# Four stacked graph layers on one core: two of the edge stages summed with features on the partitions

## The chip, the core and the metric

One core of one Trainium2 chip runs the whole kernel in one launch. The metric is the device time of an execution in microseconds (us), taken as the median of three executions. TensorE (PE in the rows, PEld its weight loads), VectorE (DVE), ScalarE (ACT) and GpSimd (POOL) each work through their own queue in order and wait for each other through semaphores; SyncE (SP) issues most DMAs.

## What is computed

Four graph layers follow each other on 50,000 nodes with 128 features and 12,500 edges (`dst` sorted). Each is added to its input and normalized over the features. Layers 2 and 4 are the ones that matter here:

```python
# layer 2: two graph convolutions with self loops, dinv = 1/sqrt(degree)
out = x @ W;  agg[n] = sum over edges (s -> n) of out[s] * dinv[s] * dinv[n];  return agg + b     # 128 -> 256, relu, -> 128
# layer 3: four attention heads (128 -> 4 x 32), softmax over the edges of a node, elu
# layer 4: relational convolution, twice, with 10 relations
mean[n, r] = mean of x[s] over the edges (s -> n) of relation r
h = relu(einsum('nrd,rdo->no', mean, w_rel1) + x @ root1 + b1)
h2 =     einsum('nrd,rdo->no', mean_of_h, w_rel2) + h @ root2 + b2
x = layernorm(x + layer(x))                                   # after each of the four layers
```

## The kernel before

Nodes without an edge need only dense work (groups of 512 rows). Nodes with edges are worked on in edge order: the edges fill T = 98 tiles of 128 slots, and each edge slot carries the row of its target node. A *dense* plan (`LastLayers`) of small pieces ("slots", four to a group of 512 rows) is interleaved with the edge stages: `over_all_tiles` runs step k of a stage and then the few dense slots that `places` gives to that step. Within a step, the order of the code is the order of each engine's queue. `at(k, lag)` is the tile that an operation with that lag works on in step k; `UNROLL` = 4 tiles are a *pass*.

A sum over the edges of a node inside a tile is a matmul with the 0/1 table `same` (128x128, loaded per pass, 256 KB). Where a node's edges began in an earlier tile, a second matmul with the table `link` adds the last row of the tile before (`whole` of tile t-1), so that each tile waits for the one before it. `link` is zero but for one row, which is loaded (2 KB per pass); GpSimd clears the three buffers first (L1099). `sum_to_here` (L1154, L1157) is this pair of matmuls.

The three stages that the change touches, in the order in which they run:

- `hidden_rows` (layer 2, first convolution's inner sums). GpSimd gathers a tile of `Z1` by an indirect DMA into one of five buffers (L829); PE sums it (L1154, L1157) into one PSUM bank; ACT copies it out as `whole` (L1482); DVE adds the node's own row times `dinv` as `mid` (L1515) and scales by `dinv` as `inner` (L1508), both with one value per partition; PE transposes `inner` (L1455), ACT copies it out as `innerT` (L1494); PE multiplies by W1 (L1461), ACT applies ReLU (L1488), PE multiplies by W2 (L1471); DVE scales (L1502), adds a bias (L1510) and the result (L1521). Dense pieces beside it: among others L448, L256, L251 on PE, L486, L491, L283 on DVE and the multiplication `o` on GpSimd (L497).
- `gat_rows` (layer 3's sums and, at its end, the product of the new rows with `root1` for layer 4). Per tile: PE transposes the row tile (L1789), ACT copies it (L1818), PE multiplies by `root1` (L1794), DVE adds the bias from `b_root1_rows` (L1864); SP stores `x_root` per pass.
- `relation_rows` with `hidden=True` (layer 4's first convolution). Per tile: PE transposes the gathered rows (L1985), multiplies them with ten relation matrices in three matmuls of 256, 512 and 512 columns (L1977, `multiply(k, 0..2)`); ACT begins two accumulators (L2023), DVE adds eight more products (L2065), GpSimd joins the two accumulators (L1942); PE sums with `same` (L1993) and `link` (L1995), ACT copies `whole` (L2036), DVE adds the node's `root` row as `pre` (L2084), ACT applies ReLU into `R` (L2016), PE transposes `R` (L2006), ACT copies `hT` (L2041), PE multiplies by `root2` (L2002) and DVE adds (L2074). It is called a second time with `hidden=False`; that stage stays as it was. No dense work is left beside these two.

## Time and profile before

| | |
|---|---|
| median of 3 executions | 2266.57 us (2264.99 to 2267.72) |
| the profiled execution | 2262.74 us, of which the span from first to last instruction is 2260.2 us |
| busy, share of the span | PE 89%, DVE 79%, ACT 65%, POOL 62% |
| mean granted TensorE clock | 0.957 |

The three touched stages lie at about 820 to 1037 us, 1461 to 1622 us and 1634 to 1938 us of the span. A busy share of the whole span says little, because stages differ in what limits them; the shares are read stage by stage below. Matmuls of a queue overlap in the records (a row gives 0.39 us for two instructions that are 0.22 us apart), so costs on PE are taken from start to start, not from durations.

### The profile page before, as it was taken

How to read it: one execution, taken by the hardware profiler on the slowest of the kernel's cores; microseconds unless marked ns; L12 is line 12 of the kernel's file. 1: busy time of each engine (PE TensorE's matmuls, PEld its weight loads, DVE VectorE, ACT ScalarE, POOL GpSimd, SP SyncE). 2: the span in 40 equal slices, each digit the busy share in tenths (PEclk: the TensorE clock that was granted, in tenths of full speed). 3: DMA queues.
4: the chain of work that ended last, by engine and by line, in shares of the span. 5: the costliest groups of instructions: out<-in, count | busy, mean ns of one | idle time of the engine just before them, and what ended most of it. 6: DMA issues, size and time to landing. Idle time of an engine off the chain costs nothing. (4 is left out here: it accounts for less than half of the span.)

```text
span 2260.2 us, 49652 instructions
## 1 busy us (share of the span) xinstructions
PE 2005.3 (89%) x12267; PEld 1557.5 (69%) x12267; DVE 1795.4 (79%) x5771; ACT 1469.8 (65%) x4784; POOL 1390.3 (62%) x1681
## 2 busy tenths in 40 slices
PE   4999999999778859997777998688699999799995
PEld 3888788888666649996666997477566666455552
DVE  4767899999759958885785886599688888698885
ACT  1778777778669957775666887389644444355553
POOL 2554888888337865554885764244365565478886
PEclk9999999999989969998999999799899999899997
DMA  7676788777545545655786554456523332212221
GB/s 133 224 236 209 265 263 264 263 262 261 168 159 183 174 143 168 191 179 169 236 259 190 179 189 155 127 179 219 189 69 87 87 91 80 61 55 63 67 66 37
DMA packets 289322, 372.91 MB, mean 165 GB/s; under 512 B 58598, under 2 KB 142321, under 8 KB 289044
## 3 DMA queue, kind: packets, MB, share of 16 engines
q1 hardware_dynamic: 251426, 319.08, 44.2%
q0 software_dynamic: 25088, 50.17, 7.9%
q10 hardware_dynamic: 12530, 0.50, 0.4%
q8 instruction: 108, 1.77, 0.3%
q14 instruction: 170, 1.39, 0.2%
HBM read 165.12 MB, written 205.75 MB: 164 GB/s over the span
## 5 line engine op out<-in xcount | busy, mean ns | idle before, releaser
L2065 DVE SCALAR_TENSOR_TENSOR phase_added<-phase_p_w,relation,phase_added 128x128 f32<-128x128 f32 x1176 | 338.1, 344 | 11.5 <-PE phase_p_w L1977 8.7
L1977 PE MATMUL phase_p_w<-w_rel,phase_rowsT 128*128 128x512 f32 (+1 forms) x588 | 255.1, 527 | 0.4 <-ACT phase_rowsT L2031 0.4
L1977 PE MATMUL phase_p_w<-w_rel2c,phase_rowsT 128*128 128x512 f32 (+1 forms) x588 | 240.0, 527 | 0.4 <-ACT phase_rowsT L2031 0.4
L262 ACT ACTIVATE phase_sq<-phase_y 128x512 f32<-128x512 f32 x294 | 181.2, 631 | 86.3 <-DVE phase_y L395 82.9
L497 POOL TENSOR_TENSOR phase_o<-phase_y,phase_r 128x512 f32<-128x512 f32 x98 | 104.9, 1070 | 196.8 <-DVE phase_r L288 104.9
L829 POOL DMA_INDIRECT phase_rows<-H,src_row x196 | 191.9, 979 | 54.5 <-issue 39.0
L829 POOL DMA_INDIRECT phase_rows<-X,src_row x196 | 187.3, 955 | 60.5 <-PE phase_p_T L1659 36.0
L325 PEld LDWEIGHTS phase_p_h<-W2c,phase_g 128*128 128x128 f32 x1568 | 192.8, 199 | 33.0 <-issue 33.0
L408 POOL TENSOR_TENSOR phase_x<-phase_y,phase_r 128x512 f32<-128x512 f32 x98 | 104.5, 1066 | 176.0 <-DVE phase_r L288 175.1
L325 PE MATMUL phase_p_h<-W2c,phase_g 128*128 128x128 f32 x1568 | 199.2, 283 | 13.6 <-DVE phase_y L386 13.5
L332 PE MATMUL phase_p_g<-phase_x1T,W 128*128 128x512 f32 x392 | 204.1, 602 | 3.3 <-ACT phase_x1T L272 2.0
L283 DVE TENSOR_REDUCE phase_ss<-phase_sq 128x4 f32<-128x512 f32 x294 | 198.8, 676 | 9.5 <-ACT phase_sq L262 8.1
L2065 DVE SCALAR_TENSOR_TENSOR phase_added<-phase_p_w,relation,phase_begun 128x128 f32<-128x128 f32 x392 | 119.5, 347 | 83.9 <-PE phase_p_w L1977 83.0
L1942 POOL TENSOR_TENSOR phase_joined<-phase_added 128x128 f32<-128x128 f32 x196 | 90.7, 463 | 130.7 <-DVE phase_added L2065 127.3
L2023 ACT ACTIVATE phase_begun<-phase_p_w,relation 128x128 f32<-128x128 f32 x392 | 122.4, 363 | 73.4 <-PE phase_p_w L1977 73.3
L277 ACT ACTIVATE phase_g<-phase_p_g,b_W 128x512 f32<-128x512 f32 x196 | 133.3, 680 | 49.4 <-PE phase_p_g L332 48.8
L1993 PEld LDWEIGHTS phase_p_sum<-phase_joined,phase_same 128*128 128x128 f32 x392 | 68.2, 189 | 118.0 <-POOL phase_joined L1942 62.7
L256 PEld LDWEIGHTS phase_p_y<-Wsc,phase_xT 128*128 128x128 f32 x784 | 106.0, 197 | 59.8 <-issue 58.0
L2036 ACT COPY phase_whole<-phase_p_sum 128x128 f32<-128x128 f32 x196 | 52.0, 265 | 137.4 <-PE phase_p_sum L1995 136.5
L350 ACT ACTIVATE phase_x<-phase_y,phase_r 128x128 f32<-128x128 f32 x392 | 136.2, 400 | 6.6 <-PEq L848 6.6
L1977 PEld LDWEIGHTS phase_p_w<-w_rel2c,phase_rowsT 128*128 128x128 f32 x588 | 97.9, 193 | 56.5 <-issue 48.6
L829 POOL DMA_INDIRECT phase_rows<-Z,src_row x98 | 93.5, 954 | 69.7 <-PE phase_p_sum L1157 64.7
...
## 6 DMA issues: line engine op xcount, KB each, us to landing
H<-phase_h SPq DMA_DIRECT2D x196, 256.0 KB, 3.2
X<-phase_x SPq DMA_DIRECT2D x196, 256.0 KB, 4.3
...
```

Source lines behind the costliest of these rows:

```text
L256: last = self.nc.tensor.matmul(self.P[bank][:, t, :], self.buf(lhsT, g)[:, t, :], self.W[weight][:, :], start=True, stop=True)
L262: act.activation(self.buf(dst, g)[:, :, :], self.buf(src, g)[:, :, :], ACT.Square).then_inc(self.S[dst], 1)
L277: act.activation(self.buf(dst, g)[:, :, :], self.P[bank][:, :, :], ACT.Relu, bias=bias).then_inc(self.S[dst], 1)
L283: self.nc.vector.tensor_reduce(self.buf(dst, g)[:, :], self.buf(src, g)[:, :, :], AX.X, ALU.add).then_inc(self.S[dst], 1)
L325: last = self.nc.tensor.matmul(self.P["p_h2"][:, t, :], self.buf(f"g{k}", g)[:, t, :], self.W["W2c"][:, k, :], start=(k == 0), stop=(k == 1))
L332: self.nc.tensor.matmul(self.P[f"p_g{k}"][:, :, :], self.W["W1"][:, k * F:(k + 1) * F], self.buf("x1T", g)[:, :, :], start=True, stop=True ...
L350: act.activation(self.buf("x2", g)[:, t, :], self.buf("y2", g)[:, t, :], ACT.Copy, scale=self.buf("r2", g)[:, t:t + 1]).then_inc(self.S["x ...
L497: pool.tensor_tensor(self.buf("o", g)[:, :, :], self.buf("y4", g)[:, :, :], over_rows(self.buf("r4", g)), ALU.mult).then_inc(self.S["o"], 1)
L829: pool.indirect_dma_start(out=out[t % GATHERS][:, :], out_offset=None, in_=table, in_offset=bass.IndirectOffsetOnAxis(ap=index, axis=0)).t ...
L1977: nc.tensor.matmul(p_w[(PARTS * (t % UNROLL) + n) % BANKS][:, 0:b - a, :], rowsT[v][:, :], w[:, a:b, :], start=True, stop=True).then_inc(s ...
L2023: act.activation(begun[v][:, r, :], p_w[PARTS * (t % UNROLL) % BANKS][:, r, :], ACT.Copy, scale=plane(D["relation"], t, PAIR + r, PAIR + r ...
L2065: nc.vector.scalar_tensor_tensor(out=added[v][r % 2][:, :], in0=p_w[(PARTS * (t % UNROLL) + n) % BANKS][:, r % RG, :], scalar=plane(D["rel ...
```

## The change

The two edge stages now compute their sums transposed: the gathered (or joined) rows become the stationary operand and `same` the moving one, so that features lie on the partitions and edge slots run along the free axis. The `link` matmul goes: DVE adds `link` (the row of marks, now loaded to all 128 partitions, 256 KB per pass) times the last column of the tile before, in the instruction that takes the sum out of PSUM. `link` needs no clearing any more.

In `hidden_rows`, `dinv` now varies along the free axis. It is transposed once, stored to DRAM and loaded back per pass to all partitions (`scale`, 256 KB per pass). PE transposes the node's own row from `R` (already times `dinv`) in place of `inner`; DVE adds it to `whole` as `mid`; GpSimd multiplies `mid` by `scale` and gives `innerT` directly. In `gat_rows` the product with `root1` is computed transposed for a pass at once, with ACT adding the bias per partition, so that `x_root` is stored transposed. In `relation_rows` (hidden) the sum with `root` moves to GpSimd, ReLU gives `hT` directly, and PE transposes back to give `R`; `multiply(k, 2)` is now ahead of the sum.

```diff
@@ class TileLoads: load (spread=True)
+            marks = self.marks[tiles:tiles + count, :].rearrange("t e -> (t e)")
+            sp.dma_start(self.link_[n][:, 0:count, :].rearrange("p t e -> p (t e)"), row_vector(marks)).then_inc(self.s[f"tables_loaded{n}"], 16)
@@ def hidden_rows
-    STEPS = T + 17
+    STEPS = T + 15
-        loads = TileLoads(nc, m, io, s, "summed")
+        loads = TileLoads(nc, m, io, s, "whole_full", spread=True)
             def _(pool):
                 m.clear_ended(pool)
-                loads.clear(pool)
...
+                    if (t := at(k, 6)) is not None:
+                        j, v = t // UNROLL, t % 2
+                        pool.wait_ge(s["mid_full"], t + 1)
+                        pool.wait_ge(s[f"scales_loaded{j % LOADS}"], 16 * (j // LOADS + 1))
+                        wait(pool, s["g_multiplied"], t - 1)
+                        pool.tensor_tensor(innerT[v][:, :], mid[v][:, :], scale[j % LOADS][:, t % UNROLL, :], ALU.mult).then_inc(s["innerT_full"], 1)
             def _(pe):
-                        nc.tensor.transpose(p_T[v][:, 0:F], inner[v][:, :], W["ident"][:, :]).then_inc(s["inner_transposed"], 1)
+                    if (t := at(k, 5)) is not None:
+                        wait(pe, s["mid_full"], t)
+                        nc.tensor.transpose(p_T[:, 0:F], plane(D["R"], t, 0, F), W["ident"][:, :]).then_inc(s["self_transposed"], 1)
...
-                        sum_to_here(pe, nc, p_sum, loads, rows_[t % GATHERS][:, :], whole, F, s, t)
+                        loads.ready(pe, t)
+                        wait(pe, s["whole_full"], t - 1)
+                        nc.tensor.matmul(p_sum[t % 2][:, 0:F], rows_[t % GATHERS][:, :], loads.same(t), start=True, stop=True).then_inc(s["summed"], 1)
             def _(act):
-                        act.copy(whole[v][:, :], p_sum[0][:, 0:F]).then_inc(s["whole_full"], 1)
-                        act.copy(innerT[v][:, :], p_T[v][:, 0:F]).then_inc(s["innerT_full"], 1)
             def _(dve):
+                            nc.vector.scalar_tensor_tensor(out=whole[v][:, :], in0=loads.link(t), scalar=whole[1 - v][:, F - 1:F], in1=p_sum[v][:, 0:F],
+                                                           op0=ALU.mult, op1=ALU.add).then_inc(s["whole_full"], 1)
-                        nc.vector.tensor_scalar(inner[v][:, :], mid[v][:, :], column(D["dinv"], t), None, ALU.mult).then_inc(s["inner_full"], 1)
-                        nc.vector.scalar_tensor_tensor(out=mid[v][:, :], in0=plane(D["Y"], t, 0, F), scalar=column(D["dinv"], t), in1=whole[v][:, :],
-                                                       op0=ALU.mult, op1=ALU.add).then_inc(s["mid_full"], 1)
+                        nc.vector.tensor_tensor(mid[v][:, :], p_T[:, 0:F], whole[v][:, :], ALU.add).then_inc(s["mid_full"], 1)
             def _(sp):
+                    if k == 1:
+                        sp.wait_ge(s["scales_full"], 1)
+                        sp.dma_start(io["dinv_rows"], scale_rows[:, :]).then_inc(s["scales_stored"], 16)
+                        sp.wait_ge(s["scales_stored"], 16)
+                    if k % UNROLL == 2 and k // UNROLL < PASSES:
+                        j, n = k // UNROLL, tiles_in(k // UNROLL)
+                        wait(sp, s["innerT_full"], UNROLL * (j - LOADS + 1))
+                        sp.dma_start(scale[j % LOADS][:, 0:n, :].rearrange("p t e -> p (t e)"),
+                                     row_vector(io["dinv_rows"][UNROLL * j:UNROLL * j + n, :].rearrange("t e -> (t e)"))).then_inc(s[f"scales_loaded{j % LOADS}"], 16)
@@ def gat_rows
-                        nc.tensor.matmul(p_root[v][:, 0:F], x3T[v][:, :], W["root1"][:, :], start=True, stop=True).then_inc(s["root_multiplied"], 1)
+                    if (t := at(k, 22)) is not None and ends_pass(t):
+                        nc.tensor.matmul(p_root[j % 2][:, 0:(b - a) * F], W["root1"][:, :], x3T[j % 2][:, 0:b - a, :],
+                                         start=True, stop=True).then_inc(s["root_multiplied"], 1)
+                    if (t := at(k, 23)) is not None and ends_pass(t):
+                        act.activation(D["R"][:, a:b, :].rearrange("p t f -> p (t f)"), p_root[j % 2][:, 0:(b - a) * F], ACT.Identity,
+                                       bias=W["b_root1"][:, :]).then_inc(s["root_full"], 1)
-                        act.copy(x3T[v][:, :], p_T[v][:, 0:F]).then_inc(s["x3T_full"], 1)
+                        act.copy(x3T[j % 2][:, 0:b - a, :].rearrange("p t f -> p (t f)"), p_T[j % 2][:, 0:(b - a) * F]).then_inc(s["x3T_full"], 1)
-                        nc.vector.tensor_tensor(plane(D["R"], t, 0, F), p_root[t % 2][:, 0:F], W["b_root1_rows"][:, :], ALU.add).then_inc(s["root_full"], 1)
@@ def relation_rows (hidden)
+                        if (t := at(k, 5)) is not None:
+                            pool.tensor_tensor(pre[v][:, :], whole[v][:, :], root[u][:, :], ALU.add).then_inc(s["pre_full"], 1)
+                    if hidden:
+                        multiply(k, 2)
+                            nc.tensor.matmul(p_sum[:, 0:F], joined[v][:, :], loads.same(t), start=True, stop=True).then_inc(s["summed"], 1)
-                        nc.tensor.transpose(p_hT[:, 0:F], plane(D["R"], t, 0, F), W["ident"][:, :]).then_inc(s["h_transposed"], 1)
+                        nc.tensor.transpose(p_h[:, 0:F], hT[v][:, :], W["ident"][:, :]).then_inc(s["h_transposed"], 1)
-                        act.activation(plane(D["R"], t, 0, F), pre[v][:, :], ACT.Relu).then_inc(s["h_full"], 1)
+                        act.activation(hT[v][:, :], pre[v][:, :], ACT.Relu).then_inc(s["hT_full"], 1)
-                        act.copy(hT[v][:, :], p_hT[:, 0:F]).then_inc(s["hT_full"], 1)
+                        act.copy(plane(D["R"], t, 0, F), p_h[:, 0:F]).then_inc(s["h_full"], 1)
+                            nc.vector.scalar_tensor_tensor(out=whole[v][:, :], in0=loads.link(t), scalar=whole[1 - v][:, F - 1:F], in1=p,
+                                                           op0=ALU.mult, op1=ALU.add).then_inc(s["whole_full"], 1)
-                            nc.vector.tensor_tensor(pre[v][:, :], whole[v][:, :], root[u][:, :], ALU.add).then_inc(s["pre_full"], 1)
```

In the middle of `hidden_rows`, PE's queue held before, for one tile and a dense piece:

```order
L1455 MATMUL phase_p_T<-ident,phase_inner 128x128
L1461 MATMUL phase_p_g<-phase_innerT,W 128x128 x2
L1154 MATMUL phase_p_sum<-phase_rows,phase_same 128x128
L1157 MATMUL phase_p_sum<-phase_whole,phase_link 128x128
L1471 MATMUL phase_p_out<-W2c,phase_gT 128x128 x2
```

and holds now, in the same place (`R` is the node's own row, `p_sum` the sums in PSUM):

```order
L1465 MATMUL phase_p_T<-ident,R 128x128
L1474 MATMUL phase_p_g<-phase_innerT,W 128x128 x2
L1480 MATMUL phase_p_sum<-phase_same,phase_rows 128x128
L1486 MATMUL phase_p_out<-W2c,phase_gT 128x128 x2
L256 MATMUL phase_p_hT<-root2c,phase_hT 128x128 x4
```

One matmul of a tile is gone, and the transposition has another source. GpSimd's queue in the same stage, which before held runs of four or five gathers between two `o`, holds now:

```order
L828 DMA phase_rows<-Z,src_row 128x128
L1454 TENSOR_TENSOR phase_innerT<-phase_mid,phase_scale 128x128
L828 DMA phase_rows<-Z,src_row 128x128
L1454 TENSOR_TENSOR phase_innerT<-phase_mid,phase_scale 128x128
L497 TENSOR_TENSOR phase_o<-phase_y_0,phase_r_1 128x512
```

A multiplication stands behind every gather. In the first relation stage (`p_w` the products with the relation matrices), PE's queue held for one tile before:

```order
L1977 MATMUL phase_p_w<-w_rel,phase_rowsT 128x256
L1985 MATMUL phase_p_T<-ident,phase_rows 128x128
L1977 MATMUL phase_p_w<-w_rel,phase_rowsT 128x512
L1993 MATMUL phase_p_sum<-phase_joined,phase_same 128x128
L1995 MATMUL phase_p_sum<-phase_whole,phase_link 128x128
L1977 MATMUL phase_p_w<-w_rel,phase_rowsT 128x512
L2002 MATMUL phase_p_out<-root2c,phase_hT 128x128
L2006 MATMUL phase_p_hT<-ident,R 128x128
```

and holds now:

```order
L2011 MATMUL phase_p_w<-w_rel,phase_rowsT 128x256
L2019 MATMUL phase_p_T<-ident,phase_rows 128x128
L2011 MATMUL phase_p_w<-w_rel,phase_rowsT 128x512 x2
L2029 MATMUL phase_p_sum<-phase_same,phase_joined 128x128
L2042 MATMUL phase_p_out<-root2c,phase_hT 128x128
L2044 MATMUL phase_p_h<-ident,phase_hT 128x128
```

The second 512-column matmul moved ahead of the sum, and the `link` matmul is gone.

## Rows read from the trace of the kernel before

**Rows 1.** Windows: busy us by engine (instructions), granted clock, DMA share, GB/s
```profile
core 0: us, PE busy (x) PEld busy (x) DVE busy (x) ACT busy (x) POOL busy (x), PEclk, DMA share, GB/s
840.00:1030.00 190.00, 189.50 (x1575) 177.63 (x1573) 158.93 (x542) 142.35 (x473) 100.79 (x104) 1.00 0.57 175
1060.00:1200.00 140.00, 110.71 (x756) 89.16 (x754) 112.32 (x249) 90.29 (x246) 112.85 (x112) 1.00 0.80 247
1500.00:1600.00 100.00, 90.58 (x655) 78.42 (x654) 97.14 (x353) 92.10 (x332) 40.91 (x74) 1.00 0.64 205
1650.00:1925.00 275.00, 275.00 (x1267) 179.34 (x1267) 237.84 (x905) 134.24 (x544) 163.41 (x271) 1.00 0.31 85
```

**Rows 2.** Timeline of PE in `hidden_rows`: start us, us, engine, line, operation
```profile
943.33 0.39 PE L1154 MATMUL phase_p_sum<-phase_rows,phase_same 128*128 128x128 f32 x2
943.56 0.39 PE L1157 MATMUL phase_p_sum<-phase_whole,phase_link 128*128 128x128 f32 x2
943.78 0.61 PE L1471 MATMUL phase_p_out<-W2c,phase_gT 128*128 128x128 f32 x4
```

**Rows 3.** Line L1461, 98 tiles: duration ns min/median/max, first and last start
```profile
L1461 PE MATMUL phase_p_g<-phase_innerT,W x392: 273/276/422, 834.6 to 1031.8; 128*128 128x128 f32 x196
```

**Rows 4.** Lines by form, 840 to 1030 us: GpSimd (xcount | busy us, mean ns | idle)
```profile
L829 POOL DMA_INDIRECT phase_rows<-Z,src_row x85 | 81.2, 955 | 63.1 <-PE phase_p_sum L1157 59.8 <-issue 0.9
L497 POOL TENSOR_TENSOR phase_o<-phase_y,phase_r 128x512 f32<-128x512 f32 x19 | 19.8, 1040 | 23.2 <-DVE phase_r L288 23.2
```

**Rows 5.** Timeline of GpSimd in the second relation stage
```profile
2102.47 1.02 POOL L1951 DMA_INDIRECT out<-Y,dst_write  x1 [0.17 <-issue]
2103.79 0.96 POOL L829 DMA_INDIRECT phase_rows<-H,src_row  x1 [0.30 <-ACT Y L2047]
2104.77 0.47 POOL L1942 TENSOR_TENSOR phase_joined<-phase_added 128x128 f32<-128x128 f32 x1
2105.41 1.02 POOL L1951 DMA_INDIRECT out<-Y,dst_write  x1 [0.17 <-issue]
```

**Rows 6.** Source lines of DVE in `hidden_rows`: ns min/median/max, first and last start
```profile
L1508 DVE TENSOR_SCALAR phase_inner<-phase_mid,dinv x98: 275/408/1626, 826.4 to 1026.0; 128x128 f32<-128x128 f32 x98
L1510 DVE TENSOR_TENSOR Y<-Y,b2c x98: 276/288/323, 826.6 to 1026.8; 128x128 f32<-128x128 f32 x98
L1515 DVE SCALAR_TENSOR_TENSOR phase_mid<-Y,dinv,phase_whole x98: 337/347/354, 826.0 to 1025.0; 128x128 f32<-128x128 f32 x98
```

**Rows 7.** Waits in `output_rows`, 1060 to 1200 us: us in total, times, longest
```profile
PEld phase_p_sum L1154 <- DMA phase_rows<-H,src_row: 42.8, 43, 2.3
```

**Rows 8.** Lines by form in `gat_rows`, 1500 to 1600 us
```profile
L1864 DVE TENSOR_TENSOR R<-phase_p_root,b_root_rows 128x128 f32<-128x128 f32 x68 | 18.6, 273 | 0.0
```

**Rows 9.** Timeline of ACT and then DVE in `gat_rows`
```profile
1540.27 0.67 ACT L277 ACTIVATE phase_hT<-phase_p_hT,b_root 128x512 f32<-128x512 f32 x1
1540.84 0.26 ACT L1804 COPY phase_whole<-phase_p_sum 128x132 f32<-128x132 f32 x1
1540.99 0.28 ACT L1818 COPY phase_x3T<-phase_p_T 128x128 f32<-128x128 f32 x1
1541.14 0.51 ACT L1247 ACTIVATE Y<-Y,phase_norm_offset,phase_norm_factor 128x128 f32<-128x128 f32 x1
...
1540.56 0.28 DVE L1864 TENSOR_TENSOR R<-phase_p_root,b_root_rows 128x128 f32<-128x128 f32 x1
1540.75 0.16 DVE L1241 SCALAR_TENSOR_TENSOR phase_norm_offset<-phase_norm_moments_kept,phase_norm_factor 128x4 f32<-128x4 f32 x1
```

**Rows 10.** Timeline of PE in the first relation stage, one tile to the next
```profile
1802.74 0.39 PE L1995 MATMUL phase_p_sum<-phase_whole,phase_link 128*128 128x128 f32 x2
1802.96 1.02 PE L1977 MATMUL phase_p_w<-w_rel,phase_rowsT 128*128 128x512 f32 x2
...
1805.78 0.39 PE L1995 MATMUL phase_p_sum<-phase_whole,phase_link 128*128 128x128 f32 x2
```

**Rows 11.** Waits in the first relation stage, 1650 to 1925 us
```profile
POOL phase_joined L1942 <- DVE phase_added L2065: 98.4, 91, 2.2
DVE phase_added L2065 <- PE phase_p_w L1977: 37.2, 91, 0.4
```

**Rows 12.** Lines by form in the first relation stage, 1650 to 1925 us
```profile
L1946 POOL TENSOR_TENSOR Y<-Y,b4c 128x128 f32<-128x128 f32 x91 | 41.5, 456 | 0.0
L2084 DVE TENSOR_TENSOR phase_pre<-phase_whole,phase_root 128x128 f32<-128x128 f32 x90 | 25.4, 283 | 0.0
```

**Rows 13.** Timeline of GpSimd at the start of `hidden_rows`
```profile
819.21 1.45 POOL L1099 MEMSET phase_link<- 128x512 f32 x3 [4.61 <-POOLq L1306]
820.81 0.99 POOL L829 DMA_INDIRECT phase_rows<-Z,src_row  x1 [0.16 <-issue]
```

160 lines of the change are left out of this document (87 added, 73 removed).

## The prediction, made before the changed kernel ran

> **What bounds the kernel now.** I read the windows by stage first, since the change touches three stages and each has its own limit. In `hidden_rows` and in the first relation stage PE is busy for 189.5 of 190 us and for 275 of 275 us, at a granted clock of 1.00, which is the upper of its two levels (2.4 GHz) [rows 1]. In `gat_rows` DVE is busy for 97.1 of 100 us and ACT for 92.1, while PE has 90.6 [rows 1]. So a matmul taken out is worth its full time in the first and third of these stages, until the next engine is full; in `gat_rows` only what leaves DVE counts, as far as ACT lets it.
>
> Then the timelines, for prices. On PE I take start to start. In `hidden_rows` the `same` matmul starts at 943.33, the `link` matmul at 943.56, the next one at 943.78: 0.22 to 0.23 us each [rows 2]. In the first relation stage `link` is followed by the next matmul after 0.22 us as well, and a whole tile takes 1805.78 - 1802.74 = 3.04 us [rows 10]. In `hidden_rows` the first `p_g` starts at 834.6 and the last at 1031.8, so 97 steps take 197.2 us, 2.03 us each [rows 3].
>
> **`hidden_rows`, PE.** One matmul of 0.22 us leaves each tile; the transposition stays and only reads another tile, at the same price. A step needs 2.03 - 0.22 = 1.81 us; since the same 105 dense slots now fall on 113 steps and not 115, I count 1.82. If PE stays the limit, 0.21 x 97 = 20.4 us are won. Who is next? Three candidates.
>
> GpSimd. Today a gather takes 0.955 us, and GpSimd waits 59.8 us for PE beside 85 gathers: it has room [rows 4]. Behind each gather now comes a multiplication of 128x128. Its price is not shown for this line; the nearest is GpSimd's addition of the same form, 0.456 us [rows 12]. It follows a gather with 0.02 us between (2103.79 + 0.96 to 2104.77), and a DMA follows it with 0.17 us [rows 5]. That makes 0.96 + 0.02 + 0.46 + 0.17 = 1.61 us. The dense `o` of 1.04 us comes once in 4.3 steps, after the multiplication [rows 4], so 0.24 more: **1.85 us** a step against PE's 1.82. The second relation stage shows that such a queue can run without a gap: its cycle of 2.94 us (2102.47 to 2105.41) is what GpSimd's three instructions and their gaps add up to [rows 5]. Below, the price could be that of the multiplication hidden in a wait, above, that of a longer one; bounds 1.6 and 2.0 us a step.
>
> DVE. It is busy for 158.9 of 190 us, 1.70 us of a step [rows 1]. `inner` goes (0.41 us in the middle), one instruction that takes `whole` out of PSUM comes (0.35 us, the form of L1515), and `mid` loses its multiplication (0.35 to about 0.28) [rows 6]. That gives 1.57 to 1.70 us: not the limit, but it has little left. ACT loses two copies and cannot be.
>
> DMA. A step moves 175 GB/s x 2.03 us = 355 KB. The tables `link` and `scale` add 256 KB each per four tiles, 128 KB a step: 483 KB in 1.85 us is 261 GB/s. At 247 GB/s in `output_rows` the DMA engines are busy for 0.80 of the time [rows 1], so this is some 0.85, and there PE waits 43 times for a gather, 42.8 us in all [rows 7]. A gather that lands later is covered as long as PE and GpSimd are several steps apart; five buffers allow about 5 x 1.85 us less the 1.6 us that GpSimd's own turn takes. Most waits of `output_rows` would fit into that, as its tiles follow each other in 1.5 us; not all.
>
> Two engines at 1.82 and 1.85 us that hand work to each other in order don't run at the larger of the two: bursts (an `o` of 1.04 us, two dense DVE instructions in one step) are not always caught. I take **1.90 us**, between 1.82 and 2.03: 0.13 x 97 = 12.6 us won, bounds 20.4 and 0.
>
> The start of the stage: three memsets (1.45 us, and a gap of 0.16) stood ahead of the first gather [rows 13] and are gone: 1.6 us. The transposition, store and reload of `dinv` is new there and lies beside the first gathers; the first multiplication needs it six steps in. SP waits for the store at step 1, and the dense loads queued behind it are wanted eight slots later; if that cover fails it costs the few us of one store. The pipeline has two steps less to fill and drain: 0 to 4.1 us, I take 1. Sum for the stage: -15.2 us (bounds -26 and +1).
>
> **`gat_rows`.** Per pass of four tiles DVE loses four additions (0.19 us apart from the next instruction, 0.76 us in all [rows 9]); PE does the same columns in one go. ACT loses four copies, which cost 0.15 us from start to start (1540.99 to 1541.14), and gains two instructions on 512 columns; such a one holds the queue for 0.57 us (1540.27 to 1540.84) [rows 9]. That is 1.14 - 0.60 = +0.54 us. A pass takes 4 x 100/68 = 5.88 us [rows 8], of which ACT is busy for 92.1%, 5.42 us; now 5.96. If its short instructions close up as the ones in [rows 9] do, and its few waits shrink with a lighter DVE, 5.6 us can be had. So the limit passes from DVE to ACT at about the same height: I take **0**, bounds -6 and +6 us (24 passes of -0.25 or +0.25 us).
>
> **First relation stage.** PE loses 0.22 us of 3.04 per tile. Who could take over? DVE is busy for 237.8 of 275 us [rows 1], and waits for PE 91 times, 0.41 us each [rows 11]. It swaps the `root` addition (0.283 us) for the `whole` instruction (0.35): 2.63 + 0.07 = 2.70 us of 2.82. GpSimd gains the `root` addition (0.46, as L1946 [rows 12]): 163.4 us in 91 tiles are 1.80 us, with it 2.26 and with the gap ahead of the gather 2.4. Its waits for DVE (98.4 us, 1.08 us a tile [rows 11]) are the room that it goes into. What is queued behind `pre` on GpSimd is a bias and the next gather, and the gather is issued three tiles ahead. The second 512-column matmul ahead of the sum only moves the sum later, with the joined rows ready for more than a tile. So PE stays the limit: 0.22 x 97 = **21.3 us** won, bounds 23 and 10 (10 if some engine stops at the 2.94 us of the next stage). At the start the memsets go here too, -1.6 us (bounds -1.6 and 0, as the gather also waits for the weights' DMA). At the end the chain from the last sum to the store is longer (GpSimd's 0.46 for DVE's 0.28, a transposition and a copy behind ReLU): +1 us (0 to 2). Sum -21.9.
>
> **A rule that speaks against this.** DVE's `inner` took 0.275 us at least, 0.408 in the middle and 1.626 at most, while the additions beside it stayed within 0.323 and 0.354 us [rows 6]: one form of instruction was held up beside GpSimd, the others, with two operands in SBUF as well, were not. The Trainium skill (SBUF — State Buffer, "Who interferes with whom") says that GpSimd and DVE share a port pair as an exclusive lock, taken by DVE in its two-port modes, and also by a DVE instruction with two SBUF inputs against a GpSimd instruction that reads SBUF. The first half agrees with L1508's spread, and the change removes that instruction; the second half would hit the new multiplication, and the rows of L1510 and L1515 show no trace of it.
>
> **The rivals.**
> - *PE stays the limit everywhere.* `hidden_rows` at 1.82 us: 20.4 + 1.6 + 2, `gat_rows` 3 won, relation 21.9: 49 us, about **2218 us**. For it speaks that GpSimd's sum exceeds PE's by 0.03 us only; against it that DVE, GpSimd, PE and DMA would all be above 85%.
> - *Late gathers or GpSimd eat the gain of `hidden_rows`.* Pitch 2.0 us and more: only 1.6 + 2 us of that stage and 21.9 of the other are won: about **2241 us**. For it speak the waits of `output_rows` [rows 7]; against it the slower pace here.
> - *The relation stage stops early*, DVE's eight chained additions or GpSimd at 2.94 us as in the next stage: 10 in place of 21.3 us: about **2240 us**. Against it: that stage has one more DMA on GpSimd.
> - *Slower: GpSimd and DVE hold each other up in `hidden_rows`.* If each multiplication on GpSimd met both of DVE's instructions on two SBUF tiles (0.29 + 0.35 us), its step would be 1.85 + 0.64 = 2.49 us: 0.46 x 97 = 45 us lost, less the 24.5 us won elsewhere: about **2287 us**. The kernel is slower from a pitch of 2.28 us, 0.43 us of hold-up a step. This is what the rule above would do if it held in full; against it stand L1510 and L1515.
>
> **How the numbers follow.** The sum is -15.2 + 0 - 21.9 = -37.1 us. Against the profiled execution's own 2262.74 us this is 2225.6; that execution lies 3.8 us below the median of the three (2266.57), which is what the result will be compared with, so I predict **2229 us**. Chances: the forecast 45%, PE the limit everywhere 20%, no gain left in `hidden_rows` 22%, an early stop in the relation stage 6%, the slower case 7%. The bounds of all terms but the slower case add up to -57 and -1 us (2210 to 2266); they don't fall together, and the rivals but the slower one lie between 2218 and 2241, so for 8 in 10 I take **2213 to 2248 us**. What can be told from no change is about 0.2%, 4.5 us: faster 92%, same 2%, slower 6%.
>
> **What would show it.** In the profile after: `hidden_rows` with 97 steps in about 184 us and GpSimd busy for over 85% of it; the new multiplication at 0.46 us; no line L1157 there; GpSimd's wait for PE gone. `gat_rows` with ACT in DVE's place near 97% and a pass still near 5.9 us. The first relation stage with PE busy throughout and 2.82 us a tile. The prediction is wrong if the multiplication on GpSimd takes 0.6 us or more, if PE waits for gathers in `hidden_rows`, or if ACT makes `gat_rows` longer by more than 6 us.

## The result, and the profile after

| | before | after |
|---|---|---|
| median of the executions | 2266.38 us (4, 2264.99 to 2267.72) | 2250.38 us (4, 2248.20 to 2252.20) |
| span of the profiled execution | 2260.2 us | 2248.2 us |

The ratio is 0.9929, 95% interval 0.9918 to 0.9941: faster by 16.0 us, 0.7%. Forecast were 2229 us, in a range from 2213 to 2248. The sign held, the size didn't: less than half of the 37.1 us came.

The two profiled executions are 12.7 us apart (2262.74 and 2250.05) and their spans 12.0. The medians are 16.0 apart, since the profiled execution before lay 3.6 us under the median in the table and the one after 0.3. Where the 12.0 went is read off by marks that both traces have, each the start of a matmul. In us:

| stretch | before | after | change | forecast |
|---|---|---|---|---|
| start to the first `p_g` of `hidden_rows` | 834.6 | 831.6 | -3.0 | -2.6 |
| 97 steps of `hidden_rows`, first to last `p_g` | 197.2 | 193.6 | -3.6 | -12.6 |
| to the last sum of `output_rows` | 168.2 | 168.6 | +0.4 | 0 |
| to the first `p_w` of the relation stage (`gat_rows` lies in it) | 434.5 | 448.1 | +13.6 | -1.6 |
| first relation stage, first to last `p_w` | 296.4 | 274.7 | -21.7 | -21.3 |
| to the first `p_w` of the second relation stage | 17.4 | 20.6 | +3.2 | +1 |
| from there to the end | 311.9 | 311.0 | -0.9 | 0 |

The windows of the kernel after, over the stretches of [rows 1] (busy us by engine, instructions, granted clock, DMA share, GB/s):

```profile
core 0: us, PE busy (x) PEld busy (x) DVE busy (x) ACT busy (x) POOL busy (x), PEclk, DMA share, GB/s
840.00:1030.00 190.00, 177.51 (x1423) 162.16 (x1422) 175.27 (x551) 109.05 (x296) 148.05 (x198) 1.00 0.78 237
1060.00:1200.00 140.00, 112.06 (x741) 89.81 (x740) 112.43 (x249) 89.99 (x246) 107.97 (x108) 0.99 0.79 245
1500.00:1600.00 100.00, 83.48 (x513) 63.67 (x511) 79.93 (x263) 89.58 (x274) 40.03 (x74) 1.00 0.59 189
1650.00:1925.00 275.00, 271.58 (x1157) 169.36 (x1155) 252.14 (x964) 120.85 (x480) 212.05 (x382) 1.00 0.39 109
```

In `hidden_rows` no engine is full. The first window runs past the end of the stage, which now comes earlier; in 840 to 1010 us, inside the stage in both traces, PE has fallen from 169.8 to 159.7 of 170 us and DVE has risen from 141.3 to 157.9. In `gat_rows` no engine is full either: ACT has 89.6 of 100, DVE has fallen from 97.1 to 79.9. Both stages wait on hand-overs. The window of the relation stage also runs past its end: its last `p_w` starts at 1916.6.

**The relation stage** did as forecast. PE's timeline in it, one tile to the next (start us, us; left out are the matmuls between), answers to [rows 10]: 1804.53 - 1801.71 = 2.82 us, where it was 3.04.

```profile
1801.71 0.38 PE L2029 MATMUL phase_p_sum<-phase_same,phase_joined 128*128 128x128 f32 x2
1801.93 0.39 PE L2042 MATMUL phase_p_out<-root2c,phase_hT 128*128 128x128 f32 x2
1802.15 0.27 PE L2044 MATMUL phase_p_h<-ident,phase_hT 128*128 128x128 f32 x1
...
1804.53 0.38 PE L2029 MATMUL phase_p_sum<-phase_same,phase_joined 128*128 128x128 f32 x2
```

Its waits, 1650 to 1925 us (us in total, times, longest), answer to [rows 11]: GpSimd's wait for the added products shrank from 98.4 to 45.4 us, since it took over the `root` addition (98 of them, 455 ns each, priced at 456), and DVE's wait for PE from 37.2 to 18.1.

```profile
POOL phase_joined L1970 <- DVE phase_added L2102: 45.4, 94, 1.5
DVE phase_added L2102 <- PE phase_p_w L2011: 18.1, 88, 0.3
```

GpSimd's timeline at the end of the stage, before and then after, shows its last addition and its first instruction of the next stage (L1099 and L1098 are the same memset). The last `p_w` starts at 1930.9 before and at 1916.6 after. In between GpSimd's own queue holds it (POOLq): the trace has a `DRAIN` there, 8.75 us long before and 8.56 after.

```profile
1932.76 0.63 POOL L1942 TENSOR_TENSOR phase_joined<-phase_added 128x128 f32<-128x128 f32 x1 [2.06 <-DVE phase_added L2065]
1942.43 1.45 POOL L1099 MEMSET phase_link<- 128x512 f32 x3 [9.04 <-POOLq L1913]
...
1921.93 0.46 POOL L1977 TENSOR_TENSOR phase_pre<-phase_whole,phase_root 128x128 f32<-128x128 f32 x1 [0.95 <-DVE phase_whole L2122]
1931.01 1.45 POOL L1098 MEMSET phase_link<- 128x512 f32 x3 [8.62 <-POOLq L1940]
```

**`hidden_rows`.** Its `p_g` row answers to [rows 3]: (1025.2 - 831.6)/97 = 2.00 us a step.

```profile
L1474 PE MATMUL phase_p_g<-phase_innerT,W x392: 273/275/582, 831.6 to 1025.2; 128*128 128x128 f32 x196
```

The waits in 840 to 1010 us. Before, DVE waited for PE's `p_out` (first line); now PE waits for DVE's `R`, the read-out of `p_out` that is called z below (second line), and GpSimd's multiplication waits a little for both:

```profile
DVE R L1502 <- PE phase_p_out L1471: 27.9, 46, 1.6
...
PE phase_p_out L1486 <- DVE R L1521: 10.3, 19, 1.2
POOL phase_innerT L1454 <- DVE phase_mid L1531: 6.8, 18, 0.8
POOL phase_innerT L1454 <- PE phase_p_g L1474: 6.7, 20, 0.5
```

PE waits for no gather, and once, 0.3 us, for GpSimd's product. DVE's timeline at one of the 19 places shows what stands ahead of z: two additions of the dense work on 512 columns, then the new `whole`.

```profile
942.92 0.69 DVE L486 TENSOR_TENSOR phase_p_hT<-phase_p_hT,b4c 128x512 f32<-128x512 f32 x1
943.75 0.69 DVE L491 TENSOR_TENSOR phase_y<-phase_p_hT,phase_x 128x512 f32<-128x512 f32 x1
944.36 0.34 DVE L1517 SCALAR_TENSOR_TENSOR phase_whole<-phase_link,phase_whole,phase_p_sum 128x128 f32<-128x128 f32 x1
944.61 0.35 DVE L1521 TENSOR_SCALAR R<-phase_p_out,dinv 128x128 f32<-128x128 f32 x1
```

PE's timeline there: its next `p_out`, which needs the one PSUM bank that z empties, follows at 945.10.

```profile
944.31 0.39 PE L1480 MATMUL phase_p_sum<-phase_same,phase_rows 128*128 128x128 f32 x2
945.10 0.68 PE L1486 MATMUL phase_p_out<-W2c,phase_gT 128*128 128x128 f32 x4 [0.41 <-DVE R L1521]
```

In the lines by form, 840 to 1010 us, the bias addition of [rows 6] (288 ns in the middle, 323 at most) has grown, and the multiplication on GpSimd costs about what was forecast (0.47 us for 0.46):

```profile
L1525 DVE TENSOR_TENSOR Y<-Y,b2c 128x128 f32<-128x128 f32 x85 | 34.0, 400 | 0.0
...
L828 POOL DMA_INDIRECT phase_rows<-Z,src_row x86 | 84.8, 986 | 13.8 <-issue 9.9 <-PE phase_p_g L1474 0.9
L1454 POOL TENSOR_TENSOR phase_innerT<-phase_mid,phase_scale 128x128 f32<-128x128 f32 x85 | 40.1, 471 | 14.8 <-DVE phase_mid L1531 6.8 <-PE phase_p_g L1474 6.7
```

**`gat_rows`.** The waits, 1500 to 1600 us: PE's `link` matmul waits for ACT's `whole` (the first line is from before, the others from after), and ACT for the product that it now reads out.

```profile
PEld phase_p_sum L1783 <- ACT phase_whole L1804: 6.1, 20, 0.7
...
PEld phase_p_sum L1807 <- ACT phase_whole L1829: 23.7, 38, 1.5
PE phase_p_sum L1807 <- ACT phase_whole L1829: 15.7, 22, 1.3
...
ACT R L1842 <- PE phase_p_root L1818: 7.2, 13, 0.7
```

### The profile page after: what moved, and what is told of

Same layout as the page of the kernel before. It is cut to its first block and busy times, and to the rows that moved or that the text cites. A ratio compares the mean times of both kernels' runs of the same rounds, so it can differ in the third digit from the quotient of the medians.

```text
span 2248.2 us, 48123 instructions
## 1 busy us (share of the span) xinstructions
PE 1964.9 (87%) x11734; PEld 1498.9 (67%) x11734; DVE 1792.1 (80%) x5673; ACT 1416.0 (63%) x4443; POOL 1477.4 (66%) x1871
## 5 line engine op out<-in xcount | busy, mean ns | idle before, releaser
L2102 DVE SCALAR_TENSOR_TENSOR phase_added<-phase_p_w,relation,phase_added 128x128 f32<-128x128 f32 x1176 | 328.9, 342 | 10.8 <-PE phase_p_w L2011 8.0
L2011 PE MATMUL phase_p_w<-w_rel,phase_rowsT 128*128 128x512 f32 (+1 forms) x588 | 239.5, 526 | 0.4 <-ACT phase_rowsT L2070 0.4
L325 PEld LDWEIGHTS phase_p_h<-W2c,phase_g 128*128 128x128 f32 x1568 | 193.2, 199 | 32.2 <-issue 32.2
L325 PE MATMUL phase_p_h<-W2c,phase_g 128*128 128x128 f32 x1568 | 199.7, 283 | 12.7 <-DVE phase_y L386 12.7
L2011 PEld LDWEIGHTS phase_p_w<-w_rel,phase_rowsT 128*128 128x128 f32 x588 | 97.6, 192 | 56.9 <-issue 25.8
L448 PE MATMUL phase_p_hT<-phase_x3T,root 128*128 128x512 f32 x196 | 110.7, 648 | 27.8 <-DVE phase_y L491 27.7
L1501 ACT ACTIVATE phase_gT<-phase_p_g,b_W 128x128 f32<-128x128 f32 x196 | 61.5, 365 | 95.4 <-PE phase_p_out L1486 81.5
```

What stands on the lines that cost most here:

```text
L325: last = self.nc.tensor.matmul(self.P["p_h2"][:, t, :], self.buf(f"g{k}", g)[:, t, :], self.W["W2c"][:, k, :], start=(k == 0), stop=(k == 1))
L448: self.nc.tensor.matmul(self.P["p_hT"][:, :, :], self.W["root1"][:, :], self.buf("x3T", g)[:, :, :], start=True, stop=True).then_inc(self. ...
L2011: nc.tensor.matmul(p_w[(PARTS * (t % UNROLL) + n) % BANKS][:, 0:b - a, :], rowsT[v][:, :], w[:, a:b, :], start=True, stop=True).then_inc(s ...
L2102: nc.vector.scalar_tensor_tensor(out=added[v][r % 2][:, :], in0=p_w[(PARTS * (t % UNROLL) + n) % BANKS][:, r % RG, :], scalar=plane(D["rel ...
```

## The experiments

Theories at the start: in `gat_rows`, ACT's new long instructions delay `whole`, which `link` waits for; in `hidden_rows`, DVE is the limit, made longer by GpSimd. Rivals: the stages are longer for reasons outside the edits (dense work, DMA traffic), or by the amount of work of another engine. A stretch of one profiled execution repeats well where its code is the same: the 97 steps take 193.2 to 193.6 us in the ten experiments that have the changed `hidden_rows` as it is, and the first relation stage 273.8 to 275.2 us in all eighteen. Stretches are therefore named beside the times. Not all repeat so well: from the last `p_g` of `hidden_rows` to the last sum of `output_rows` the same code takes 167 to 172 us, and from there to the first copy of `whole` in `gat_rows` 262 to 265, so a difference of 1 or 2 us in a way that contains one of these is not clear of noise. The experiments ran in five groups, in which the kernel before took 2262.11 to 2267.24 us; between groups the ratios to it are to be compared, not the times.

### `gat_rows`

**e1: per tile again.** PE, ACT and DVE as before, with `root1` as the stationary operand:

```diff
-   nc.tensor.matmul(p_root[j % 2][:, 0:(b - a) * F], W["root1"][:, :], x3T[j % 2][:, 0:b - a, :], ...)
+   nc.tensor.matmul(p_root[v][:, 0:F], W["root1"][:, :], x3T[v][:, :], ...)
-   act.activation(D["R"][:, a:b, :]..., p_root[j % 2][...], ACT.Identity, bias=W["b_root1"][:, :])
+   nc.vector.tensor_scalar(plane(D["R"], t, 0, F), p_root[t % 2][:, 0:F], W["b_root1"][:, 0:1], None, ALU.add)
```

> The changed kernel (2250.4 us) with x_root still transposed, but in gat_rows per tile as in the kernel before: one transposition, one ACT copy, one 128-column matmul and one DVE addition of b_root1 a tile. Theory: the passes on 512 columns cost gat_rows 9.8 us and the drain into the relation stage 3.5 us. Then the first to the last copy of whole takes 139 us again in place of 148.6, and the kernel about 2238 us (2235 to 2241). Rival: gat_rows is longer because the dense work or the DMA traffic of the stages ahead reaches it later; then it keeps its 148 us and the kernel stays at 2247 us or more.

Measured: 2245.05 us, ratio 0.9914 (0.9891 to 0.9937). First to last `whole` 142.9 us, from the last sum of `output_rows` to the first `p_w` 441.9 (before 434.5, after 448.1): about half. The row of the new DVE instruction says why the undoing was incomplete:

```profile
L1888 DVE TENSOR_SCALAR R<-phase_p_root,b_root x98: 326/334/352, 1486.2 to 1623.6; 128x128 f32<-128x128 f32 x98
```

It adds one value per partition, and takes 334 ns where the addition of a tile took 273 [rows 8], on a DVE that is full here.

**e5: the same with a cheap addition.**

```diff
-   nc.vector.tensor_scalar(..., p_root[t % 2][:, 0:F], W["b_root1"][:, 0:1], None, ALU.add)
+   nc.vector.tensor_tensor(..., p_root[t % 2][:, 0:F], W["b_root1"][:, 0:1].to_broadcast([F, F]), ALU.add)
```

> As e1_root_per_tile, but DVE adds b_root1 with a tensor_tensor whose second operand is the column broadcast over 128 elements, in place of a tensor_scalar with a scalar per partition. In e1 that instruction took 333 ns against 273 in the kernel before, on a DVE that is busy for 98% of gat_rows. Theory: the 0.06 us in each of 98 tiles, 5.9 us, is why e1 got back only 5.7 of the 9.8 us (142.9 us from the first to the last copy of whole, against 138.8); here the instruction takes 273 ns, the stretch 139 us, and the kernel about 5 us less than e1, 2239 us. Rival: the stretch stays at 142 us or more, since the dense work meets it differently.

Measured: 2241.21 us, ratio 0.9890 (0.9872 to 0.9908); 139.1 us, and 438.7 to the first `p_w`.

```profile
L1888 DVE TENSOR_TENSOR R<-phase_p_root,b_root x98: 266/273/292, 1488.0 to 1619.9; 128x128 f32<-128x128 f32 x98
```

So the new form of `gat_rows` itself costs the 9.4 us between 438.7 and 448.1, and transposing `x_root` needs none of it. Of the other 4.2 us, some 2 lie ahead of the first `whole`, in the stretch that varies by 3 us with the same code, and 1.7 behind the last; these were not followed up.

**e2, e3, e6, e9: the read-out of the product moved.** e2 gives it to DVE as a `tensor_scalar` of 512 columns; the others change the steps on ACT:

```diff
@@ e3 (e9: 24, with the store at 25)
-   if (t := at(k, 23)) is not None and ends_pass(t):    # ACT reads out p_root
+   if (t := at(k, 25)) is not None and ends_pass(t):
@@ e6: copy of x3T 21 -> 22, matmul 22 -> 23, read-out 23 -> 24, store 24 -> 25
```

> The changed kernel with the passes of 512 columns kept, but b_root1 is added by DVE on 512 columns, not by ACT. Theory: ACT's read-out at the head of its queue holds up the copy of whole, for which PE's link matmul waits; with it on DVE, gat_rows gets back most of its 9.8 us and the kernel takes 2238 to 2242 us. Rival: the four-tile transposition copy on ACT and the 512-column matmul on PE are what delays whole; then at most 4 us come back, 2246 us or more.

> The changed kernel with ACT's read-out of the root product (and its store) two steps later, so that the product is long there when ACT comes to it; the work of every engine is the same. Theory (waiting): ACT waited 7.2 us in 100 for this product; without that wait gat_rows is 5 to 10 us shorter, 2241 to 2246 us. Rival (work): the two 512-column instructions are simply too much for ACT between two copies of whole; then less than 3 us, 2247 us or more.

> The changed kernel with its passes of 512 columns on ACT, but no two of ACT's 512-column instructions of gat_rows in one step: grown stays, the copy of x3T is one step later, the root product's read-out one step later too (with the matmul between them and the store). Theory: what delays the copy of whole is a burst of two or three such instructions in front of it; e3 put all three in one step and took 155.5 us from the first to the last copy, against 148.6. One to a step then gives 141 to 145 us, the kernel 2241 to 2246 us. Rival: the amount of work on ACT; then 148 us as in the changed kernel.

> The changed kernel with ACT's read-out of the root product (and its store) one step later and nothing else moved, so that two steps lie between the matmul and its read-out and no further 512-column instruction falls into the same step. e3 took the wait away and put three such instructions in one step, e6 put them apart and kept the wait (8.5 us in 100). Theory (waiting): without the 7.2 us of waits the first to the last copy of whole take 140 to 143 us, the kernel 2241 to 2246 us. Rival (amount): the 0.47 us more a pass on ACT are the cost; then 147 to 149 us, the kernel 2248 us or more.

| | first to last `whole` | last sum to first `p_w` | kernel, ratio |
|---|---|---|---|
| changed kernel | 148.6 | 448.1 | 2250.38, 0.9929 |
| e2, DVE reads out | 145.8 | 443.9 | 2245.14, 0.9907 (0.9880 to 0.9934) |
| e3, two steps later | 155.5 | 456.2 | 2251.88, 0.9942 (0.9919 to 0.9965) |
| e6, spread | 148.1 | 451.2 | 2248.97, 0.9929 (0.9912 to 0.9945) |
| e9, one step later | 147.2 | 446.6 | 2247.99, 0.9911 (0.9894 to 0.9927) |

The theory of waiting fell. e9 has no wait of ACT for the product left, and its stretch is 147.2 us; ACT now waits 7.7 us in 100 for PE's sums instead, and is busy for 90.3. e3, with three long instructions in one step, has the longest stretch, but that says little: its profiled execution (2259.01 us) lies 7.1 us above the run's median, with a granted clock of 0.97 in 1500 to 1600 us where the changed kernel has 1.00. By the ratios e3 and the changed kernel can't be told apart. e6, with one long instruction to a step, is no shorter than the changed kernel (its wait for the product remained, 8.5 us). e2 gave back 2.8 us of the 9.8 between the copies, which is its rival's side (at most 4); its read-out is the costlier form of e1, 0.74 us on 512 columns.

**e13, e14, e17, e18: the batching taken apart.** e13 has ACT's copy of four tiles and the rest per tile; e14 the matmul and read-out of four tiles and the copy per tile; e17 both, with DVE's cheap addition for the read-out; e18 nothing batched, and ACT reads out:

```diff
@@ e18, against e5
-   nc.vector.tensor_tensor(plane(D["R"], t, 0, F), p_root[t % 2][:, 0:F], W["b_root1"][:, 0:1].to_broadcast([F, F]), ALU.add)
+   act.activation(plane(D["R"], t, 0, F), p_root[t % 2][:, 0:F], ACT.Identity, bias=W["b_root1"][:, :])
```

> gat_rows with one half of the batching: ACT copies the four transpositions in one instruction of 512 columns, but PE multiplies and DVE reads out tile by tile (three steps later than in e5, to come after the copy). Theory: ACT's long copies hold up whole, for which PE's link waits; then the first to the last copy of whole take 144 us or more. Rival: PE's 512-column matmul is the cost; then 141 us or less, as in e5 (139.1).

> gat_rows with the other half: ACT copies tile by tile, PE multiplies four tiles at once (512 columns) and DVE reads 512 columns out with a tensor_tensor. Theory (ACT's long copies): 139 to 141 us as in e5, since ACT has nothing long that it had not before. Rival (the matmul of 512 columns stands between two sums on PE for 0.87 us): 144 us or more.

> The changed kernel with both halves of the batching, and the read-out of 512 columns on DVE as a tensor_tensor (about 0.69 us) in place of ACT's activation; e2 had it as a tensor_scalar (0.74 us) and took 145.8 us from the first to the last copy of whole. Theory (work given to ACT is the cost, the batching is harmless): 139 to 142 us, the kernel 2239 to 2243 us. Rival (both halves together hold up the chain of link and whole): 144 us or more, 2245 us or more.

> As e5, tile by tile, but ACT reads out the root product with the bias, not DVE: ACT, 92% busy in e5, gets four instructions a pass of some 0.17 us from start to start, 0.7 us in 5.7, and DVE loses 0.76. Theory (work given to ACT): the first to the last copy of whole take 148 us or more with nothing batched. Rival (batching): 143 us or less.

| | first to last `whole` | last sum to first `p_w` | kernel |
|---|---|---|---|
| e5, per tile, DVE | 139.1 | 438.7 | 2241.21, 0.9890 (0.9872 to 0.9908) |
| e13, copy batched | 139.6 | 438.5 | 2243.16, 0.9894 (one run) |
| e14, matmul batched | 140.1 | 436.9 | 2242.62, 0.9891 (one run) |
| e17, both, DVE | 144.1 | 440.1 | 2244.86, 0.9896 (0.9873 to 0.9920) |
| e18, per tile, ACT | 145.5 | 444.4 | 2248.38, 0.9919 (one run) |
| changed kernel, both, ACT | 148.6 | 448.1 | 2250.38, 0.9929 (0.9918 to 0.9941) |

Over the whole way to the first `p_w`, the batching is nearly free with DVE reading out (e17 +1.4 us against e5; e13 and e14 not slower), and the read-out on ACT costs 5.7 us per tile and, batched, 8.0 (e17 to the changed kernel). Between the copies alone e17 is 5 us longer, as its rival said, but its drain (from the last copy to the first `p_w`) is 3 us shorter. e18 lies between what its theory and its rival named; its read-out holds ACT's queue for 0.26 us a tile, 1.04 a pass, not the 0.7 that were expected. e18's window shows the engine that is full then:

```profile
1500.00:1600.00 100.00, 87.26 (x617) 74.11 (x617) 82.42 (x269) 99.50 (x378) 40.40 (x74) 1.00 0.61 195
```

Most of the cost is thus the work that went from DVE to ACT. Batched, that engine doesn't read as full (89.6 of 100): it waits 7.2 us for the product and 2.1 for PE's sums, and in e9, without the first, 7.7 for the sums. That the long instructions themselves make these waits, in the chain from `link` to `whole` and back, fits but was not shown by itself.

### `hidden_rows`

**e4: the stage as before**, with e1's `gat_rows`.

> As e1_root_per_tile, and hidden_rows is that of the kernel before; what is left of the change is the first relation stage alone. Theory: that stage is worth 21.7 us less about 3 us of its longer drain, so this takes 2247 to 2250 us, and e1 is 6 to 9 us faster by its hidden_rows. Rival: the gain of hidden_rows is only shifted into the stage behind it; then the two are within 3 us.

Measured: 2249.57 us, ratio 0.9931 (0.9905 to 0.9956); 97 steps take 197.1 us again, and the last sum of `output_rows` comes at 1200.6, not 1194.1. e4 is 4.5 us slower than e1, less than the 6 to 9 expected, and their intervals overlap; by the marks the stage is worth 6.5 us. What remains in e4 is the relation stage: 275.2 us from `p_w` to `p_w`.

**e7: does GpSimd's multiplication hold up DVE?** (As all that follow, on e5.)

```diff
-   pool.tensor_tensor(innerT[v][:, :], mid[v][:, :], scale[j % LOADS][:, t % UNROLL, :], ALU.mult)
+   pool.memset(innerT[v][:, :], 0.5)      # 512 columns, 531 ns
```

> As e5, and in hidden_rows GpSimd's multiplication is replaced by a memset of 512 columns, which waits for the same but reads no SBUF (left out: the second layer's inner sums by the inverse root degrees; the values are wrong from there). Theory: GpSimd's reading of SBUF holds up DVE's bias addition with two SBUF operands, 400 ns in place of 297, on a DVE that is busy for 93%; here it takes 300 ns again, and 97 steps of hidden_rows take 184 to 187 us in place of 193.6. Rival: the bias is slower because of the denser DMA traffic or the queue itself; then it stays near 400 ns and the stage at 193 us.

Measured: the stage takes 193.6 us, as with the multiplication. Lines by form, 840 to 1010 us:

```profile
L1525 DVE TENSOR_TENSOR Y<-Y,b2c 128x128 f32<-128x128 f32 x85 | 34.6, 407 | 0.0
```

My theory fell: the bias is as slow beside a memset. Sorted by what GpSimd was doing, 80 of the 85 bias additions of the changed kernel fall into four kinds (the others, 0.28 us, met a gather and the multiplication behind it, or nothing): beside a gather 62 of them, 0.28 us in the middle and 0.49 at most; beside the multiplication and the gather behind it 1, 0.28; beside the dense work's `o` of 128x512 15, 0.80 to 0.89; with a multiplication and an `o` in turn 2, 1.20 and 1.22. Two of them in DVE's timeline of the changed kernel:

```profile
940.01 0.28 DVE L1525 TENSOR_TENSOR Y<-Y,b2c 128x128 f32<-128x128 f32 x1
...
941.40 0.35 DVE L1521 TENSOR_SCALAR R<-phase_p_out,dinv 128x128 f32<-128x128 f32 x1
941.67 0.80 DVE L1525 TENSOR_TENSOR Y<-Y,b2c 128x128 f32<-128x128 f32 x1
942.46 0.29 DVE L1531 TENSOR_TENSOR phase_mid<-phase_p_T,phase_whole 128x128 f32<-128x128 f32 x1
```

and GpSimd's at that time:

```profile
940.87 0.46 POOL L1454 TENSOR_TENSOR phase_innerT<-phase_mid,phase_scale 128x128 f32<-128x128 f32 x1
941.28 1.04 POOL L497 TENSOR_TENSOR phase_o<-phase_y,phase_r 128x512 f32<-128x512 f32 x1
942.47 0.98 POOL L828 DMA_INDIRECT phase_rows<-Z,src_row  x1
```

At all 15 places the bias starts inside `o` and ends some 0.15 us after `o` does. z, which reads PSUM, is not held at any of 15 such places (0.35 us).

**e10: without the bias; e11: less DMA traffic.**

> As e5, and in hidden_rows the addition of b2c to Y on DVE is left out (the layer's bias is missing). Theory: DVE's instruction with two SBUF operands is held up by GpSimd's o of 128x512 (0.80 us beside it, 0.28 beside a gather or the new multiplication), whichever such instruction comes first; with the bias gone, some of the y instructions (two SBUF operands, 0.34 us) take 0.5 us or more beside o, and mid (one operand in PSUM) never does. DVE has 0.20 us and part of the hold-up less a step: 97 steps take 184 to 189 us in place of 193.4. Rival: the bias alone was held up by something of its own; then y stays at 0.34 us.

> As e5, and in hidden_rows the link and scale tables are loaded in full for the first three passes only, and one tile of four from then on (values are wrong from there): some 96 KB a step less DMA traffic. Theory: the denser traffic (DMA share 0.82, 250 GB/s) is no limit, since no wait for a gather shows; 97 steps keep 193 us within 1. Rival: the traffic slows gathers and dense loads; then 3 us or more come back.

e10: 191.6 us in place of the 184 to 189 expected, only 1.6 less than e5's 193.2, though DVE falls from 158.8 busy us in 170 (e5) to 134.4. PE still waits for z 19 times, 8.8 us. Two of the `y` instructions start beside `o` alone and take 0.60 us; `mid` stays at 0.29 at four such places. In e15, three bias additions beside the multiplication alone take 0.43 to 0.55 us. So it is the kind of instruction that is held, by either of GpSimd's operations that read SBUF, not the bias as such, and DVE's load is not what sets the pace. e11: 193.4 us at a DMA share of 0.70 in place of 0.82 (201 GB/s for 250); the traffic is no limit.

**e8, e15, e16: z moved.** e8 gives z to ACT, e15 leaves it on DVE and puts it ahead of `whole`, e16 has it on ACT ahead of the two ReLU instructions.

```diff
@@ e8
-   nc.vector.tensor_scalar(plane(D["R"], t, 0, F), p_out[:, 0:F], column(D["dinv"], t), None, ALU.mult)
+   act.activation(plane(D["R"], t, 0, F), p_out[:, 0:F], ACT.Copy, scale=column(D["dinv"], t))
@@ e15, DVE's step: whole, z, bias, mid, y  ->  z, whole, bias, mid, y
@@ e16, ACT's step in e8: relu, relu, z  ->  z, relu, relu
```

> As e5, and in hidden_rows the read-out of p_out times the inverse root degree goes from DVE (347 ns a step) to ACT; nothing is left out. Theory: DVE, busy for 1.86 of 2.00 us, is the limit, and PE waits for this very read-out 19 times, 10.3 us in 170. Then a step takes 1.86 to 1.92 us (GpSimd and PE next), 97 steps 181 to 186 us, and the kernel is 8 to 12 us faster than e5. Rival: PE and GpSimd hand work to each other at 2.0 us whatever DVE does; then the stage keeps 193 us.

> As e5, and in hidden_rows z stands ahead of whole in DVE's queue in each step; every engine's work is the same. Theory: once in a group of dense work, DVE's two 512-column additions (1.44 us) and then whole (0.25) stand ahead of z, and PE waits 0.54 us with p_out, 19 times in 170 us; with z first that wait is 0.25 us shorter, and 97 steps take 188 to 190 us in place of 193.4. Rival: whole, which then comes later, is waited for instead; no gain, 193 us or more.

> As e8 (z on ACT), with z ahead of the two ReLU instructions in ACT's queue in each step. Theory: e8's p_out still waited for z, 2.6 us in 170, and each p_out behind a dense step started some 0.07 us late; with z first that goes and 97 steps take 185 to 188 us in place of 188.9. Rival: ACT then waits for p_out before the ReLU that the next p_out needs; the step closes into a loop and takes 1.95 us or more, 189 us or more.

| | 97 steps | kernel, ratio |
|---|---|---|
| e5 | 193.2 | 2241.21, 0.9890 (0.9872 to 0.9908) |
| e15, z first on DVE | 189.3 | 2240.31, 0.9879 (0.9863 to 0.9896) |
| e8, z on ACT | 188.9 | 2235.08, 0.9872 (0.9855 to 0.9889) |
| e16, z first on ACT | 181.1 | 2230.54, 0.9841 (0.9825 to 0.9857) |

Against e5, e15 changes nothing but a place in a queue and returns 3.9 us of the stage; PE's wait for z falls from 10.4 to 5.2 us in 170. In the kernel's time that is not to be seen: the ratios of e5 and e15 overlap, and `output_rows` behind it took 2.6 us longer in e15's profile. e8's stage missed the 181 to 186 us that were expected, and e16, which differs from e8 only in the place of z in ACT's queue, did better than its 185: (1012.2 - 831.1)/97 = 1.87 us a step.

```profile
L1474 PE MATMUL phase_p_g<-phase_innerT,W x392: 272/275/580, 831.1 to 1012.2; 128*128 128x128 f32 x196
```

e16 computes all that the changed kernel computes, and is faster than it (ratio 0.9841 for 0.9929, intervals apart) and than the kernel before; part of that is the `gat_rows` of e5.

**e12: e8 with the multiplication on DVE.**

> As e8 (z on ACT), and the multiplication by the inverse root degrees moves from GpSimd to DVE; nothing is left out. In e8 DVE was busy for 1.53 us of a step of 1.947, GpSimd for 1.64 with some 0.3 us of short gaps and waits, and PE waited 5.2 us for GpSimd's product. Theory: GpSimd and its hand-over to PE set e8's pace; on DVE (0.20 to 0.28 us more a step) the step falls to 1.85 to 1.92 us, 97 steps to 180 to 186 us, the kernel 2 to 8 us below e8. Rival: PE's own work, or DVE once more, sets it; then 188 us or more.

Measured: 188.4 us, 2237.17 us, ratio 0.9868 (0.9852 to 0.9885). GpSimd falls from 143.0 to 100.6 busy us in 170 and waits for PE again, 49.7 us, and the stage gains 0.5 us. So GpSimd was not e8's limit; the rival held.

## Why the prediction was right in part

- **The first relation stage: right.** -21.7 us against -21.3, 2.82 us a tile as named, at the prices named. Two smaller terms of it were off. The 1.6 us for the memsets that are gone did not come: the first gather now starts 1.2 us after the weights' load is issued, not 2.2, but PE, which waits for that gather by the trace, starts 6.6 us after it and not 5.2. The bound of 0 had allowed for that. The drain costs 3.2 us, not 1 (0 to 2): from the last `p_w` to the reduction of the second weights it is 1.0 longer, as worked out, but the next stage also begins 1.8 us later behind that. The sum followed the chain to the store, and another path ended last. GpSimd, which now has the `root` addition, begins its last one 5.3 us after the last `p_w`, where its last work began 1.8 us after it; the `DRAIN` of 8.6 us behind it ends at 13.9 us, later than DVE's part (12.1) and SP's wait for the last store (10.6). Before, GpSimd's `DRAIN` ended at 10.5 us, ahead of DVE's part (11.0).
- **`gat_rows`: the step that failed worst.** "The limit passes from DVE to ACT at about the same height: I take 0" (bounds -6 and +6); +9.8 us between the copies, +13.6 with start and drain. The sum of ACT's work was about right: its two long instructions hold the queue for 0.59 and 0.47 us where four copies took 0.63, 0.43 us more a pass by the starts in the traces, +0.54 forecast. The pass was 5.72 us by the copies of `whole` (138.8/97 x 4), not 5.88, and is 6.13 now. Wrong was what was made of it: 5.96 us of work a pass was trimmed to "5.6 us can be had", on the ground that short instructions close up. But ACT stands in a chain with PE, tile by tile (`link`, `whole`, `link`): with long instructions it reaches 89.6% and PE's `link` matmul waits for `whole` 23.7 us in 100, where it was 6.1. With everything short (e18) it does fill up, to 99.5%, and the way is still 5.7 us longer. ACT was already 92% busy before; DVE's 17 us of relief in 100 bought nothing. The prediction's own sign, ACT making `gat_rows` longer by more than 6 us, came.
- **`hidden_rows`, the start: right** (-3.0, forecast -2.6 with the steps saved; counted from the end of the stage before, 16.1 us became 12.1, and 11.9 to 13.4 in the runs with the same start). **Its pitch: the other step that failed**, 2.00 for 1.90, inside its bounds, so a term of 12.6 us was 3.6. GpSimd's price was right, and PE's floor of 1.82 stands untested, as no run went below 1.87. Late gathers and GpSimd, the reasons named by the rival of 2241 us, were not it: PE waited for no gather and once for GpSimd's product, and e11 removed a good part of the traffic for no gain. Wrong was the sentence that DVE is "not the limit, but it has little left", drawn from busy time alone. The sum of 1.57 to 1.70 us a step was also low: DVE is busy for 1.86 (157.9 of 170 us at 2.00), of which the slower bias is 0.11. But e10 shows that not the load was the limit. z is what PE's `p_out` waits for, and the change put the new `whole` ahead of z in DVE's queue, behind dense work that comes in bursts of 1.44 us. Before, DVE waited for PE at z; now PE waits for DVE. e10 took 24 busy us in 170 out of DVE and returned 1.6 of the stage; e15 took out none and returned 3.9, of the 9.0 that were missing. With z in the first place of another queue, e16 runs at 1.87 us, a little better than the 1.90 forecast, and 7.8 us of that against e8 are the place alone. What still held e15 and e8 at 189 us was not followed step by step.
- **The rule that spoke against the change** was set aside on bad evidence. The rows of the bias and of `mid` in [rows 6] showed no hold-up beside GpSimd, and from that I took that its second half doesn't bite. By the traces after, the bias is held until `o` ends, 15 of 15 times. By the Trainium skill (SBUF — State Buffer, "Who interferes with whom"), a DVE instruction with two SBUF inputs contends with a GpSimd instruction that reads SBUF; the trace agrees, with 0.80 us for 0.28, and in e7 the four that met the memset alone, which reads nothing, took 0.28. The same section says that the order of issue decides who blocks. In the kernel before, `inner` stood between z and the bias and met `o` first (15 times, 0.41 us and more, each until 0.08 us behind the end of `o`); I read the shelter that it gave as immunity. That removing `inner` exposed the bias is what the two traces show side by side; it was not tried by itself. The price is small, as the multiplication itself hardly meets the bias: 15 x 0.52 us in 170, most of it not on the path (e10). So the slower rival (2287 us) stayed far off: its mechanism is real, but it meets one instruction in five.
- **The chances.** The measured time lies 2 us above the range. Two terms missed together and to the same side. The rival of 2241 us came nearest, and by luck: it had the pitch of 2.0 us, but for another cause, and kept `gat_rows` at 0.
